# Gate and up of the first feed-forward tile ahead of three value groups, row statistics inside a quantisation, and the last tile's 192 columns shared with GpSimd

**Profiler page.** One profiled execution on the slowest core, in us unless ns is written; L12 is line 12 of the kernel. 1 busy time (PEld: TensorE's weight loads), 2 busy tenths in 40 slices (PEclk: granted clock), 3 DMA queues, 4 the chain that ended last, 5 costly groups with the idle time before them and its releaser, 6 DMA issues.

```text
span 534.9 us, 18992 instructions; the slowest of 8 cores (530.2 to 534.9 us)
## 1 busy us (share of the span) xinstructions
PE 496.9 (93%) x7842; PEld 211.7 (40%) x7842; DVE 466.1 (87%) x1358; ACT 357.1 (67%) x730; POOL 230.4 (43%) x454
## 2 busy tenths in 40 slices
PE   2799696999999999999999999999999999799995
PEld 2566342333333333333333333333333333355553
DVE  5858669999999999999999999999999666989984
ACT  6298400888888888888878888888888775122220
POOL 4045401454465776567775732333233324642100
PEclk9899968899999999999999999999999999899998
DMA  8833857113335143341442413423331000000000
GB/s 251 268 122 125 206 159 136 48 47 120 103 77 145 50 118 117 79 133 52 113 133 64 133 50 118 142 65 118 106 91 33 3 2 1 0 10 21 10 21 20
DMA packets 22743, 48.27 MB, mean 90 GB/s; under 512 B 4768, under 2 KB 14336, under 8 KB 22656
## 3 DMA queue, kind: packets, MB, share of 16 engines
q1 hardware_dynamic: 20608, 46.90, 30.6%
q0 software_dynamic: 2048, 0.15, 0.3%
HBM read 40.92 MB, written 5.96 MB: 88 GB/s over the span
## 4 chain that ended last, share of the span: by engine, by line
PE 74%; DVE 13%; ACT 4%; DMA 3%; POOL 3%; issue 2%; SPq 0%; DVEq 0%; POOLq 0%; ACTq 0%
PE p_acc L759 23%; PE p_log L747 15%; PE p_log L738 14%; PE p_max L729 9%; PE p_log L773 4%; PE p_max L875 3%; DVE part_out L1037 2%; DMA k_scr<-part 2%; PE pv L450 1%; PE p_acc L882 1%; DMA q_st<-q_scr 1%; ACT bump L305 1%; DVE f_raw L1167 1%; DVE f_raw L1174 1%; DVE f_raw L1176 1%
## 5 line engine op out<-in xcount | busy, mean ns | idle before, releaser
L1037 DVE CUSTOM_DVE_ANT_0 part_out<-p_max,sum_tab 128x512 bf16<-128x512 f32 x512 | 323.5, 687 | 24.1 <-PE p_max L729 23.8
L968 ACT ACTIVATE probs<-p_log 128x512 f32<-128x512 f32 x512 | 265.7, 603 | 65.9 <-PE p_log L747 65.3
L729 PE MATMUL p_max<-k_st,q_st 48*32 48x512 f16 x2048 | 182.9, 389 | 7.0 <-DMA q_st<-q_scr 4.6
L738 PE MATMUL p_log<-q_st,k_st 50*32 50x512 f16 x2048 | 160.1, 382 | 2.2 <-DVE p_acc L1088 2.2
L747 PE MATMUL p_log<-bias_win,pick 64*32 64x512 f16 x2048 | 159.0, 380 | 0.0
L759 PE MATMUL p_acc<-probs,v_st 128*17 128x512 f32 x1024 | 135.2, 598 | 0.0
L738 PEld LDWEIGHTS p_log<-q_st,k_st 50*32 50x32 f16 x2048 | 43.9, 91 | 120.3 <-ACT probs L968 104.1
L729 PEld LDWEIGHTS p_max<-k_st,q_st 48*32 48x32 f16 x2048 | 51.3, 91 | 59.5 <-DVE part_max L1037 39.3
L1221 POOL DMA_DIRECT2D q_st<-shiftT x64 | 37.1, 580 | 77.6 <-ACT shiftT L948 77.4
L747 PEld LDWEIGHTS p_log<-bias_win,pick 64*32 64x32 f16 x2048 | 51.9, 93 | 19.4 <-issue 0.2
L1228 POOL TENSOR_SCALAR neg_max<-row_max 128x4 f32<-128x4 f32 x32 | 7.1, 223 | 88.8 <-DVE row_max L1045 88.6
(11 more groups left out here) (148 smaller groups left out, 552.1 us busy)
## 6 DMA issues: line engine op xcount, KB each, us to landing
bias_win<-g_scr SPq DMA_DIRECT2D x64, 190.0 KB, 3.0
sum_tab<-g_scr SPq DMA_DIRECT2D x16, 736.0 KB, 4.4
k_st<-k_scr SPq DMA_DIRECT2D x30, 192.0 KB, 3.8
k_scr<-part SPq DMA_DIRECT2D x8, 384.0 KB, 4.3
q_st<-q_scr SPq DMA_DIRECT2D x32, 96.0 KB, 3.6
X<-in_x SPq DMA_DIRECT2D x4, 512.0 KB, 11.6
q_scr<-part SPq DMA_DIRECT2D x4, 384.0 KB, 2.9
f_raw<-in_w_gu SPq DMA_DIRECT2D x1, 1408.0 KB, 15.7
```

The costliest lines, as they stand in the source:

```text
L729: last = nc.tensor.matmul(p_max[lo:lo + COLS, n % MAX_SLOTS, :], q_st[side:side + STACK, b, at + lo:at + lo + COLS], k_st[side:side + STAC ...
L738: nc.tensor.matmul(p_log[lo:lo + COLS, bank_of(i, POS_LOG[kt]), :], k_st[side:side + rows, stack(i), kt * P + lo:kt * P + lo + COLS], q_st ...
L968: nc.scalar.activation(probs[:, kt, :], p_log[:, bank_of(i, POS_LOG[kt]), :], ACT.Exp).then_inc(s_prob, 1)
L1037: nc.vector.tensor_tensor_reduce(out=part_out[:, slot, :], in0=p_max[:, slot, :], in1=sum_tab[:, buf(s), at:at + CH], scale=1.0, scalar=-3 ...
```

**Starting point.**

| what | before |
|---|---|
| time, median of 3 runs (lowest to highest) | 537.62 us (536.43 to 537.75) |
| the profiled execution: time, span of its slowest core | 537.02 us, 534.9 us |
| spans of the 8 cores | 530.2 to 534.9 us |
| busy over the span: PE, DVE, ACT, POOL | 93%, 87%, 67%, 43% |
| 440 to 450 us: PE, DVE, ACT, POOL busy of 10 us, granted clock | 10.00, 4.70, 6.47, 4.73; 1.00 |
| 457.5 to 472.7 us: PE, DVE, ACT, POOL busy of 15.2 us, granted clock | 11.68, 13.61, 4.25, 11.74; 0.89 |
| 480 to 510 us: PE, DVE busy of 30 us, granted clock | 27.47, 29.16; 1.00 |
| 518.5 to 527.4 us: PE, DVE, ACT, POOL busy of 8.9 us | 4.39, 8.30, 1.49, 0 |
| 527.4 to 535 us: PE busy of 7.6 us, granted clock | 4.85; 0.72 |
| gate and up of tile 0 on PE | from 444.37 to 449.36 us |
| statistics of tiles 4 to 7 on DVE (L1131) | from 459.85 to 461.25 us |

**Task.**

```python
h = layernorm(x) * (1 + ca) + sa
x = x + ga * attention(h)            # 16 heads of 16, length 2048, Gaussian-bump position bias
h = layernorm(x) * (1 + cb) + sb
x = x + gb * ffn(h)
# ffn: gate, up = fp4_linear(h, w_gate), fp4_linear(h, w_up); fp4_linear(silu(gate) * up, w_down)
# fp4_linear quantises its input and its weight in blocks of 16 along the last dimension:
#   scale = max(|block|) / 6, each value to the grid 0, .5, 1, 1.5, 2, 3, 4, 6, times scale
# widths: x 256, gate and up 704 each
```

**Change tried.** On TensorE, the turning of tile 0's inputs moves into the last attention step, ahead of its logits 12 to 15; gate and up of tile 0 follow these logits, and the value groups 1, 2 and 3 come behind them. Before the turning of tile 0's products stand eight matmuls whose result nothing reads. ScalarE normalises tile 1 four logit tiles sooner, and tile 3 before the silu of tile 1 and not after it. GpSimd makes the input of tile 1 ahead of the sums of step 30 and that of tile 2 ahead of the finish of step 30. On VectorE, the reciprocal of step 30 stands behind tile 1's quantisation; that of step 31 and the statistics of tiles 4 to 7 stand inside the quantisation of tile 0, ahead of its fifth and its eighth instruction; the residuals stand behind the first instruction of a quantisation. Of the last tile's products, VectorE takes the first steps of the last 192 columns, then the 512, and GpSimd does the other steps of the 192 except the masking of bits; VectorE, not ScalarE, copies these out of PSUM.

```diff
@@ TensorE
+                    def turn_first_input():
+                        pe.wait_ge(s_q, 1)
+                        pe.wait_ge(s_ftc, DVE_JOBS)
+                        pe.wait_ge(s_guc, len(f_jobs) - DVE_JOBS)
+                        for f in range(FC):
+                            last = nc.tensor.transpose(p_max[:, 0, f * P:(f + 1) * P], qd[:, 0, f * P:(f + 1) * P], ident)
+                        last.then_inc(s_tx, 1)
...
+                                if i == STEPS - 1 and first == GATE_AT:      # GATE_AT = 12
+                                    turn_first_input()
...
-                                if pair == 0 and vi >= 0:
+                                if pair == 0 and vi >= 0 and (i, j) != (STEPS - 1, NQ - 1):
                                     values(vi, vj)
...
-                    for j in range(2, NQ - 1):
+                    gate_up(0)
+                    for j in range(1, NQ):
                         values(STEPS - 1, j)
-                    gate_up(0)
-                    values(STEPS - 1, NQ - 1)
...
+                        if t == 0:
+                            pe.wait_ge(s_acc, STEPS)
+                            for _ in range(8):
+                                nc.tensor.matmul(p_dn[:, 0:D], ident, wdg[:, 0, :], start=True, stop=True)
...
-                    for piece, (k0, k1) in enumerate(((0, FULL), (FULL, FT))):
-                        pe.wait_ge(s_q, T + LAG + piece)
-                        after(pe, s_tc, T - 2)
-                        to_rows(T - 1, FC + k0, FC + k1).then_inc(s_t, 1)
+                    after(pe, s_tc, T - 2)
+                    pe.wait_ge(s_q, T + LAG)
+                    to_rows(T - 1, FC, FC + FULL).then_inc(s_t, 1)
+                    pe.wait_ge(s_qrest, 1)
+                    to_rows(T - 1, FC + FULL, FC + FT).then_inc(s_t, 1)
@@ ScalarE
-                            if i == STEPS - 1 and kt == 11:
+                            if i == STEPS - 1 and kt == 7:
                                 act.wait_ge(s_rows, 1)
                                 act.wait_ge(s_fstep, FSTEPS * len(f_pieces))
                                 normalise(1)
...
-                        if t >= 0 and t + LAG + 1 < T:
+                        if t > 0 and t + LAG + 1 < T:
...
+                        if t < 0:
+                            normalise(3)
                         if t + LAG < T:
                             silu(t + LAG)
...
-                    act.wait_ge(s_t, T + 1)
-                    copy_rest(u).then_inc(s_tc, 1)
@@ VectorE
-                            reciprocal(STEPS - 2)
+                    reciprocal(STEPS - 2)
                     for t in range(T - 1):
...
-                        if t >= 2:
-                            residual(t - 2)
...
                         if t == 0:
-                            row_statistics(1, TPC, T)
+                            hooks = {4: lambda: reciprocal(STEPS - 1), 7: lambda: row_statistics(1, TPC, T)}
+                        elif t >= 2:
+                            hooks = {1: lambda: residual(t - 2)}
+                        else:
+                            hooks = {}
+                        quantise(t, 0 if t + LAG < T else D, QW, t + LAG, hooks)
...
+                    last_product(FULL_AT, QW)
+                    last_maxima(FULL_AT, QW).then_inc(s_invrest, 1)
+                    last_product(D, FULL_AT)
+                    link(last_maxima(D, FULL_AT))
+                    x_n, bg = xn[:, D:FULL_AT], big[:, D:FULL_AT]
+                    link(nc.vector.tensor_tensor(blocks(x_n), blocks(src[:, D:FULL_AT]), wide(inv, D, FULL_AT), ALU.mult))
+                    dve.wait_ge(s_rest2, 1)
+                    nc.vector.tensor_single_scalar(big[:, FULL_AT:QW].bitcast(i32), xn[:, FULL_AT:QW].bitcast(i32), 0x7F800000,
+                                                   ALU.bitwise_and).then_inc(s_bitsrest, 1)
...
+                    residual(t - 1)
+                    u = t % 2
+                    dve.wait_ge(s_t, T + 1)
+                    nc.vector.tensor_copy(qT[:, u, FULL_AT:TAIL_AT], p_t[:, u, REST:REST_END])
+                    nc.vector.tensor_copy(qT[0:FTAIL, u, TAIL_AT:], p_t[0:FTAIL, u, REST_END:REST_END + P]).then_inc(s_tcrest, 1)
                     residual(t)
@@ GpSimd
+                    modulated(1)
                     group_sums(STEPS - 2)
-                    modulated(1)
+                    modulated(2)
                     finish(STEPS - 2)
-                    modulated(2)
...
+                    pool.wait_ge(s_invrest, 1)
+                    nc.gpsimd.tensor_tensor(blocks(x_n), blocks(src[:, FULL_AT:QW]), wide(inv, FULL_AT, QW),
+                                            ALU.mult).then_inc(s_rest2, 1)
+                    pool.wait_ge(s_bitsrest, 1)
+                    nc.gpsimd.tensor_scalar(bg, bg, 1.0, MAGIC, ALU.max, ALU.mult).then_inc(s_rest2, 1)
+                    pool.wait_ge(s_rest2, 2)
+                    nc.gpsimd.tensor_tensor(x_n, x_n, bg, ALU.add).then_inc(s_rest2, 1)
+                    pool.wait_ge(s_rest2, 3)
+                    nc.gpsimd.tensor_tensor(x_n, x_n, bg, ALU.subtract).then_inc(s_rest2, 1)
+                    pool.wait_ge(s_rest2, 4)
+                    pool.wait_ge(s_t, T - 2)
+                    nc.gpsimd.tensor_tensor(blocks(qd[:, (T - 1) % 2, FULL_AT:QW]), blocks(x_n), wide(top, FULL_AT, QW),
+                                            ALU.mult).then_inc(s_qrest, 1)
```

More of the change, by code:

```diff
@@ L515, in adaln_block_kernel @@
         DVE_JOBS = 6
+        GATE_AT = 12
         TURNED_AT = (14, 16, 19)
@@ L578, in adaln_block_kernel @@
             row_at = lambda k: k * P if k < FC else CH + (k - FC) * P if k < FC + FULL else (k - FULL) * P
+            REST = row_at(FC + FULL)
+            REST_END = REST + TAIL_AT - FULL_AT
             LAG = 2
@@ L603, in adaln_block_kernel @@
             p_dn = p_acc
+            s_tail, s_invrest, s_rest2, s_bitsrest, s_qrest, s_tcrest = (sem(n) for n in (
+                "s_tail", "s_invrest", "s_rest2", "s_bitsrest", "s_qrest", "s_tcrest"))
             (s_h0, s_gs, s_hh, s_q, s_tx, s_t, s_txc, s_tc, s_gu, s_dn, s_res, s_bns, s_var2, s_step,
@@ L916, in _ @@
                             pe.wait_ge(s_tc, t + 1)
-                            if t == 0:
-                                pe.wait_ge(s_acc, STEPS)
                             after(pe, s_res, t)
                             down(t, 0, FT).then_inc(s_dn, 1)
-                    for piece, (k0, k1) in enumerate(((0, FULL), (FULL, FT))):
-                        pe.wait_ge(s_q, T + LAG + piece)
-                        after(pe, s_tc, T - 2)
-                        to_rows(T - 1, FC + k0, FC + k1).then_inc(s_t, 1)
+                    after(pe, s_tc, T - 2)
[3 more added lines that the diff above has]
+                    to_rows(T - 1, FC + FULL, FC + FT).then_inc(s_t, 1)
                     pe.wait_ge(s_res, T - 1)
@@ L927, in _ @@
                     down(T - 1, 0, FULL)
-                    pe.wait_ge(s_tc, T + 1)
+                    pe.wait_ge(s_tcrest, 1)
                     down(T - 1, FULL, FT).then_inc(s_dn, 1)
@@ L984, in copy_rest @@
                     def copy_rest(u):
[L985 to L988, removed]
+                        nc.scalar.copy(qT[:, u, FULL_AT:TAIL_AT], p_t[:, u, REST:REST_END])
+                        return nc.scalar.copy(qT[0:FTAIL, u, TAIL_AT:], p_t[0:FTAIL, u, REST_END:REST_END + P])
                     def silu(t):
@@ L1150, in residual, with quantise, step @@
                         nc.vector.tensor_tensor(res[:, t % 2, :], p_dn[:, 0:D], X[:, t, :], ALU.add).then_inc(s_res, 1)
-                    def quantise(t, lo, hi, n, between=None):
-                        done = n * QOPS
+                    blocks = lambda ap: ap.rearrange("p (n k) -> p n k", k=BLOCK)
+                    wide = lambda ap, lo, hi: ap[:, lo // BLOCK:hi // BLOCK].unsqueeze(2).broadcast_to(
+                        (P, (hi - lo) // BLOCK, BLOCK))
+                    def quantise(t, lo, hi, n, hooks={}):
+                        def step(k):
+                            if k in hooks:
+                                hooks[k]()
+                            dve.wait_ge(s_step, n * QOPS + k)
                         blk = slice(lo // BLOCK, hi // BLOCK)
-                        blocks = lambda ap: ap.rearrange("p (n k) -> p n k", k=BLOCK)
-                        wide = lambda ap: ap.unsqueeze(2).broadcast_to((P, (hi - lo) // BLOCK, BLOCK))
                         s_in, x_n, bg, tp, iv = src[:, lo:hi], xn[:, lo:hi], big[:, lo:hi], top[:, blk], inv[:, blk]
@@ L1159, in quantise @@
                         nc.vector.tensor_reduce(tp, blocks(s_in), AX.X, ALU.max, apply_absolute_value=True).then_inc(s_step, 1)
-                        dve.wait_ge(s_step, done + 1)
+                        step(1)
                         nc.vector.tensor_scalar(tp, tp, 1.0 / 6.0, 1e-12, ALU.mult, ALU.max).then_inc(s_step, 1)
```

(53 more changed lines are left out.)

**Outcome.** About level: a run takes 0.45% less time than it did.

| | before | after |
|---|---|---|
| time, median of 8 runs each | 537.50 us | 535.22 us |
| ratio, 95% interval | | 0.9955 (0.9940 to 0.9969) |
| the profiled execution: time, span of its slowest core | 537.02, 534.9 us | 533.57, 531.6 us |
| spans of the 8 cores | 530.2 to 534.9 us | 527.6 to 531.6 us |
| busy over the span: PE, DVE, ACT, POOL | 93%, 87%, 67%, 43% | 94%, 87%, 67%, 44% |

What follows compares the result with a forecast made beforehand. GpSimd was taken to bound the stretch after attention, VectorE the middle to 516 us; 2.1 us there plus 3.1 in the tail made 5.2, less some loss on other cores 5.0: 532.6 us, range 530.8 to 535.4.

Steps and rivals of the forecast that it cites:

- The first stretch: Attention's end to tile 2's quantisation: GpSimd bounds, scales start near 458 us, quantisation about 470.2; 2.1 us gained.
- a residual that had hidden in the wait: VectorE before tile 2's quantisation: a residual formerly hidden in the wait takes 0.35 us off the 2.5 us gain.
- The scales "still take about 9 us": GpSimd's scales of tiles 4 to 7: unchanged length of about 9 us, since VectorE keeps working beside them.
- The middle: From the first stretch to 516 us: VectorE bounds at an unchanged 9.6 us a tile; 2.1 us kept, nothing added.
- The tail: Last tile: down product runs from about 525.9 to 529.2 us at full clock, not ending at 532.27; 3.1 us gained.
- the low-clock case: Last down product in the tail: if the clock stays low, the gain is 1.6 us instead of 3.1.
- VectorE's 512 columns: Last tile's quantisation on VectorE: ends at about 524.5 us, 0.7 us later than before.
- The rival of the forecast: Tail: VectorE and GpSimd slow each other, 192 columns end past 528 us; with the stall, 539.5 us; slower: 0.04.
- Its other half: Last attention step: turning tile 0's input before logits 12 stalls it 1 us or more; within the slower case, 0.04.
- The eight unread matmuls: TensorE ahead of turning tile 0's products: they fill a 2.48 us gap and keep the clock, off the path.

**Why the prediction gave twice the gain.**

The kernel gained 2.4 us where 5.0 were forecast. The forecast had two terms, 2.1 us ahead of the last tile and 3.1 us in the tail. By the profiles the first came true, of the second 1.3 us, and the missing 1.8 us were TensorE's clock; about 1 us more is missing in the times, and its cause is open.

**The first stretch: right in the bound and, nearly, in the size.** The forecast said that GpSimd bounds here, by the scales of tiles 4 to 7, that they would start near 458 us, and that VectorE would begin tile 2's quantisation near 470.2 us, 2.5 us sooner, less 0.35 for a residual that had hidden in the wait. In the profile after, the scales start at 457.91, the quantisation at 470.46 (472.73 before), and the time from the attention's end to the last tile's first product fell by 2.17 us, from 66.78 to 64.61 (means of the 8 cores). On the core that the forecast was read from the count before was 66.48 us, so that 1.9 us of the 2.17 are the forecast's 2.1; the other 0.3 is that four cores had stood at 66.9 to 67.2 us, while all 8 stand at 64.6 with the change. With the last tile put back alone the kernel took 537.2 us against 538.3 (a ratio of 0.9974), the same count stood at 64.43 us, and the attention's end to the last residual took 80.32 us against 82.49 before and 79.00 with the whole change. This is the main cause of the measured gain: GpSimd's chain of 14 small instructions ends 2.7 us sooner after the attention (17.44 us instead of 20.12). The reason given for the early start was incomplete. Three moves are each needed, and their prices don't add up: undoing the statistics' place alone cost 1.69 us by the same count, undoing the early gate and up of tile 0 cost 1.35, and putting the normalisation of tile 3 behind the silu again cost 2.84, more than the stretch gained, so that this kernel stood at 536.5 us against 537.5 before (a ratio of 0.9988, the interval reaching over 1). Of these prices 0.1 to 0.4 us is TensorE's clock, which in all three fell on some cores behind a longer gap ahead of the turning of tile 2's products; on cores without that fall they are 1.6, 1.2 and 2.5 us. The early gate and up works by way of the reciprocal of the last attention step, which waits inside tile 0's quantisation; the forecast had not seen that way.

**The scales "still take about 9 us": 1 us short.** They took 10.0 us, as their first two instructions now fall beside VectorE's last two passes over 960 columns (1.01 and 1.11 us for 4 columns, against 0.21 and 0.20 before); with the statistics behind tile 0's quantisation these two took 0.20 us again and the scales 9.1. Tile 2's quantisation began 0.3 us behind the forecast for it. The Trainium skill, page "SBUF — State Buffer", section "Who interferes with whom", calls the ports that the two engines share an exclusive lock, and says that a VectorE instruction with two inputs in SBUF contends with a GpSimd instruction that reads SBUF. The trace agrees, with 1.01 us beside such a one and 0.20 beside the product that reads PSUM.

**The middle: right.** From tile 2 to tile 6 VectorE bounds before and after: 9.6 us a tile, 28.96 us busy of 30 with the change.

**The tail: the failed step.** "The down product runs from about 525.9 to 529.2 at full clock, instead of ending at 532.27: 3.1 us, or 1.6 if the clock stays low." The clock stayed low, and that is the step that failed. On all 8 cores the granted clock fell to 0.50 (1.2 GHz) around the last product, whose rows took 4.06 to 5.75 us (mean 4.71, before 4.70), where the same product took 3.02 at 1.00. The overlap on GpSimd shortened TensorE's gap ahead of the last turning from 2.83 to 1.90 us and moved it, and 1.90 us, behind a gap of 0.99, was still followed by the fall. All of the 1.3 us gained is the earlier start of the product. The proof is the kernel with five unread matmuls in TensorE's last two gaps: 3.02 us for the product on every core, 12.62 us from the last tile's first product to the last residual against 14.39 with the change and 15.71 before, and 534.0 us against 538.3 for the kernel before, a ratio of 0.9908. Some 3.1 us (15.71 less 12.62) were thus there to be had, but at a clock that the change itself did not secure. That they agree with the forecast's 3.1 is in part luck. The forecast had the product begin 2.0 to 2.2 us sooner and last 0.9 less, as read from one core; by the mean of the cores, with the gaps filled, it began 1.4 us sooner and lasted 1.7 less. The forecast priced the low-clock case (1.6 us; 1.32 were measured) and took the other as the likeliest without a row that showed it: in the profile before, the gaps of 2.48 and 2.83 us had both been followed by a fall on all 8 cores, and no row told that a shorter one would be spared. It seldom is: in the five kernels that have the new tail and no matmuls in its gaps, the last product kept the full clock on 7 of 40 cores. The Trainium skill, page "TensorE: Matmul & The Clock Gate", section "What's actually happening", puts it as "the default state is throttled, and activity releases the throttle"; the trace agrees, with 0.50 behind the gap and, on seven of the 8 cores, 1.00 again before the product ended.

**VectorE's 512 columns: 0.3 us more than forecast.** They ended 7.97 us after the last tile's first product, forecast 7.7, before 7.04. Two passes took 0.96 us and not 0.69, beside GpSimd's on the 192 columns. The rival of the forecast, that the 192 columns end so late that all is lost, did not come: they ended 0.4 us after the 512. Its other half, a stall of the last attention step by the turning of tile 0's input, did not come either: the attention ended 0.15 us later and not 1.

**The eight unread matmuls: right as to the path, wrong in length.** They took 3.62 us, not the 2.48 of the gap, and put off the turning of tile 0's products by 0.8 us. The delay cost nothing that shows: without them the count to the last tile's first product is 64.77 us and not 64.61, and the kernel took 535.5 us against 538.3 (a ratio of 0.9947), no worse.

**What stays open.** By the profiles the change is worth 3.3 us (82.49 less 79.00, less 0.15), and the two profiled executions differ by 3.45 us, while the medians differ by 2.3 and the ratio says 2.4 (up to 3.2). The time is that of the slowest core, and the end of the attention scatters over 4 to 5 us from core to core, with or without the change. That scatter is not the whole answer: with the last tile put back, the mean span of all cores and runs fell from 534.3 to 533.1 us, 1.3 us, where the count says 2.0 (2.17 less 0.15), and with the gaps of the tail filled to 529.9, 4.4 us where it says 5.1. The counts rest on one profiled execution each, and no run shows where the rest of the 1 us lies.

**What to carry to other kernels.**

Where one engine's long passes and another engine's short instructions meet, follow each short instruction back to all that releases it before pricing one move: here three moves were each needed, and any one left out took back 1.2 us or more. Here the last product was paid at the low clock on all 8 cores even after the gap ahead of it had been shortened by a third, from 2.83 to 1.90 us: price a shorter gap at the low clock unless a row shows otherwise, or fill it with matmuls that nobody reads, which was worth 1.8 us. And read the gain in a count from an event that the change leaves alone, core by core, where the slowest core's time scatters by more than the gain.

**What the runs showed of the hardware.**

- The same gap did not lower the clock everywhere. With a gap of 2.5 us ahead of the turning of tile 0's products the granted clock fell on all 8 cores before the change (where a second gap of 0.99 us stood behind that turning), and without the eight matmuls on 3 of 8. Two of these three then ran their last product at the full clock (3.02 us), as did three cores of the kernel with the late statistics and one each of those with the late normalisation and the late gate and up, though all 8 cores run the same instructions there. Only the kernel with filled gaps had the full clock on every core.
- Gaps ahead of the turning of tile 2's products, about 30 us behind the attention, were followed by a fall on 7 of 8 cores at 2.56 us, on 4 at 2.3, on 2 at 1.28, and on none at the 0.7 of the changed kernel; before the change two cores had a gap of 2.3 us there, and on neither did the clock fall.
- VectorE's passes of 512 columns with two inputs in SBUF took 0.96 us and not 0.69 where a GpSimd instruction with two inputs had begun first; the one that began beside a GpSimd instruction with one input took 0.69. GpSimd's of 4 columns took 1.0 to 1.1 us and not 0.20 where VectorE had such a pass under way.
